# Weaving a norm and a router into the end of an attention stage: what a hand-ordered eight-core kernel does

## Chip, cores and metric

The kernel runs on all eight cores of one Trainium2 chip, each on its own data, with no exchange between them. The metric is the device time in microseconds of the slowest core. Engines are named PE (TensorE), DVE (VectorE), ACT (ScalarE), POOL (GpSimd) and SP (SyncE, which issues the transfers).

## What is computed

The input is x of 4 images, 128 channels, 32 by 32 pixels. Six blocks follow one another:

```python
x = x + window_attention_5x5(group_norm(x))       # stage 1
x = non_local_block(x)                            # stage 2: softmax attention over pooled keys,
                                                  #   then batch norm over all images, + x
t = tokens(x)                                     # [4, 1024, 128]
t = t + causal_attention(ln(t))                   # stage 3: 8 heads, width 128
t = t + moe(ln(t), 8 experts, top 2)              # experts 1: 128 -> 128 -> 128, gelu
t = t + mamba(ln(t))                              # stage 5
t = t + moe(ln(t), 8 experts, top 2)              # experts 2: 128 -> 512 -> 128, gelu
def ln(t): return (t - mean(t)) / sqrt(var(t) + 1e-5)     # over the 128 channels
def moe(t): # logits -> keep the two largest -> weights that sum to one -> sum of w_e * expert_e(t)
```

Two cores share an image, and each writes the results of one half, 512 tokens; both keep all 1024 tokens as far as experts 1. All arithmetic that decides a result is float32, or float32 split in a high and a low part.

## The kernel before

Everything stands with channels on the 128 partitions. Each engine has one queue of instructions, written out by hand as Python functions called in order (`stage1`, `stage2`, `norm`, `stage3`, `norm`, `experts1`, `norm`, `stage5`, `experts2`), and the engines wait for each other by semaphores. A product of two float32 matrices in the attention and the experts is three matmuls (`in_parts`, lines 307 to 311): high by low, low by high, high by high; `low` (line 303) makes the low part. `end_stage` is a barrier of four engines: each drains, raises `stage_end`, and waits until all have. In the queue of before it ends stage 2, the first norm, stage 3, `experts1` and `experts2`.

**Stage 2.** It has eight units (`NT`) of 512 queries. A unit is scores on PE, `maxima` on DVE (L1393), four `exps` on ACT, `invert` on DVE, normalising on POOL, transposes on PE, `copy_probT` shared by ACT and DVE, `weighted` on PE (L754), `copy_wy` on ACT (L1937), and `stats` on DVE (L1407) for the batch norm. DVE's loop runs maxima, invert, copy, statistics; ACT's runs exps, `copy_wy`, `copy_probT`. At the end come the aggregate, a square root, scale and shift, and the addition to x (L1438, in eight pieces). Twenty filler matmuls (`idle(20, 0)`) stand in PE's queue.

**A norm** of a tile of 512 tokens is: centring matmul in full float32 (L792), copy to `dev` (DVE) and square (ACT), variances by four narrow matmuls (L797), square root (ACT), reciprocal (DVE), a spread of the inverses over the partitions by four matmuls (L803), a product on DVE (L1477), and high and low parts.

**Stage 3** has 64 steps s (`TILES`), four for each of 16 units: 8 heads of the first 512 queries, then 8 heads of the second. In step s PE transposes the probabilities of s-3, makes the scores of s, and does a quarter of the weighted sum of s-7 (`PV_LAG`); seven steps drain the queue at the end. `made_at` adds projections, the last being the query piece of step 57. DVE does `maxima(s-1)`, `invert(s-2)`, `low_probT(s-3)`; ACT does `copy_probT(s-3)` and `exps(s-1)`; POOL normalises. Then DVE adds the heads (L1527) and mixes the two halves of `XO` by `side` (L1548, L1549), since on half of the cores the core's own half is the first. During the barrier ACT and POOL split the expert weights (`high_weights1`, `low_weights1`).

**Norm and experts 1.** A norm of both tiles follows, then logits (L822) and the router on DVE for both tiles at once (L1557 to L1578), and 16 units (2 tiles by 8 experts): `up` (three matmuls), gelu on ACT (L2083), `spread` of the expert's weight (L938), `weigh` on DVE (L1590), `high_h` on ACT (L2088), `low_h` on DVE, `down` (three matmuls). Seven `up`s (`EARLY1`) precede the turn of the router's weights (`turn_weights`), and `high_h` runs six units behind gelu (`HIGH_LAG`). **Experts 2** works likewise on 32 chunks; `EARLY2` is 6.

The transfers of the second part's weights are issued by SP after the barrier of stage 3.

## Time and profile before

| what | us |
|---|---|
| median of 3 runs | 585.5 |
| range of the runs | 584.25 to 585.64 |
| the profiled execution | 584.59 |
| its span, slowest core (core 0) | 582.8 |
| spans of the eight cores | 578.5 to 582.8 |
| PE, DVE, ACT, POOL busy on core 0 | 534.4, 397.8, 379.7, 195.7 |

The span runs from the first to the last instruction of one core; 1.8 us of the execution lie around it. Busy time says which engine is full on the average, not which one sets the end in a given stage: for that, one reads stretches and idle times. In the rows below a bracket at a row's end is the time that the engine stood idle just ahead of it and what released it.

### The profile page before, as it was taken

The page shows a single profiled execution, that of the slowest core. Times are in us where ns is not written, and L with a number is a line of the kernel's source. Part 1 is how long each engine was busy: PE and PEld are TensorE (multiplying, and loading weights), DVE is VectorE, ACT ScalarE, POOL GpSimd, SP SyncE. Part 2 cuts the span into 40 slices and gives each one's busy share as a digit, 9 for nine tenths or more (in the row PEclk, how much of TensorE's full clock was granted, in tenths as well). Part 3 has the DMA queues.
Part 4 walks back from the last instruction along what each step waited for, and adds up shares of the span by engine and source line. Part 5 has one row for each costly group of instructions (what it writes and reads, how often), then busy time and mean ns, then how long its engine had stood idle before and what let it go on. Part 6 is the DMA issues. An engine that isn't in the chain of part 4 may idle for free.

```text
span 582.8 us, 11540 instructions; the slowest of 8 cores (578.5 to 582.8 us)
## 1 busy us (share of the span) xinstructions
PE 534.4 (92%) x4316; PEld 421.3 (72%) x4346; DVE 397.8 (68%) x765; ACT 379.7 (65%) x825; POOL 195.7 (34%) x249
## 2 busy tenths in 40 slices
PE   3788999999998987999999999999999799898997
PEld 2677888888864553677788888888666488466885
DVE  3568798898964454576778666766366877647665
ACT  4357788778775565666767666556465566447996
POOL 3334565465632431022323322232552003600223
PEclk9979999999999899999999999999989899997999
DMA  8600000000000000000000000020291000000000
GB/s 202 216 1 3 1 3 3 2 2 2 3 6 9 5 1 1 0 2 1 1 2 2 1 0 1 1 76 0 79 267 42 0 2 1 1 1 1 1 1 18
DMA packets 7546, 14.02 MB, mean 24 GB/s; under 512 B 3948, under 2 KB 5700, under 8 KB 7108
## 3 DMA queue, kind: packets, MB, share of 16 engines
q1 hardware_dynamic: 7492, 13.29, 7.8%
q8 instruction: 35, 0.57, 0.4%
q14 instruction: 19, 0.16, 0.1%
HBM read 12.76 MB, written 0.26 MB: 22 GB/s over the span
## 4 chain that ended last, share of the span: by engine, by line
PE 64%; issue 10%; POOL 9%; ACT 8%; DVE 6%; DMA 1%; SPq 1%; PEld 1%; PEldq 1%; DVEq 0%; ACTq 0%; POOLq 0%
PE ps L309 11%; PE ps L310 10%; PE ps L311 10%; PE ps L873 6%; PE ps L676 3%; POOL qm L2244 3%; POOL prob L2252 3%; PE ps L642 3%; PE ps L663 2%; PE ps L754 2%; PE ps L653 2%; DMA wmaskf<-in_wmask 1%; ACT prob L1926 1%; PE ps L578 1%; PE ps L792 1%
## 5 line engine op out<-in xcount | busy, mean ns | idle before, releaser
L2306 POOL TENSOR_SCALAR prob<-prob,rsum 128x128 f32<-128x128 f32 (+3 forms) x64 | 47.9, 748 | 135.9 <-DVE rsum L1513 135.9
L305 DVE TENSOR_TENSOR pTl<-ps,pTh 128x512 fp32r<-128x512 f32 (+2 forms) x96 | 50.3, 552 | 48.1 <-ACT pTh L2049 48.0
L1876 ACT ACTIVATE od<-ps 32x256 f32<-32x256 f32 x128 | 47.9, 374 | 33.1 <-PE ps L676 32.0
L2049 ACT ACTIVATE pTh<-ps 128x512 fp32r<-128x512 f32 (+2 forms) x96 | 43.6, 489 | 26.2 <-PE ps L873 25.0
L2252 POOL TENSOR_TENSOR prob<-prob,sum 128x512 f32<-128x512 f32 x32 | 34.4, 1075 | 71.0 <-DVE sum L1349 71.0
L2040 ACT ACTIVATE prob<-ps,nmax 128x128 f32<-128x128 f32 (+3 forms) x64 | 47.5, 742 | 8.4 <-DVE nmax L1506 8.0
L1506 DVE TENSOR_REDUCE nmax<-ps 128x1 f32<-128x128 f32 (+3 forms) x64 | 47.9, 748 | 0.2 <-PE ps L863 0.2
L305 DVE TENSOR_TENSOR moe_hl<-moe_h,moe_hh 128x512 fp32r<-128x512 f32 x48 | 35.7, 746 | 16.5 <-ACT moe_hh L2112 14.6
L873 PE MATMUL ps<-ident,prob 128*128 128x128 f32 x288 | 43.1, 277 | 0.9 <-POOL prob L2306 0.8
L642 PE MATMUL ps<-k,qm 64*64 64x64 f32 x1024 | 38.3, 227 | 4.6 <-POOL qm L2244 0.4
L642 PEld LDWEIGHTS ps<-k,qm 64*64 64x64 f32 x1024 | 33.8, 140 | 11.5 <-issue 11.5
L873 PEld LDWEIGHTS ps<-ident,prob 128*128 128x128 f32 x288 | 33.2, 141 | 10.2 <-POOL prob L2306 6.5
L309 PE MATMUL ps<-pTl,vh 128*128 128x512 f32 (+1 forms) x96 | 37.5, 391 | 1.1 <-DVE pTl L305 1.1
L2244 POOL TENSOR_TENSOR qm<-q,hmask 128x512 f32<-128x512 f32 x32 | 33.9, 1061 | 13.4 <-ACT q L1851 9.0
L676 PE MATMUL ps<-probT,vw 64*128 64x128 f32 x512 | 38.1, 289 | 0.1
L309 PE MATMUL ps<-xl,qh 128*128 128x512 f32 (+2 forms) x96 | 37.5, 391 | 0.0
L676 PEld LDWEIGHTS ps<-probT,vw 64*128 64x128 f32 x512 | 32.1, 191 | 4.8 <-issue 2.3
L663 PE MATMUL ps<-w,xband 128*128 128x128 f32 x256 | 35.2, 282 | 0.0
L1340 DVE TENSOR_REDUCE max<-ps 128x8 f32<-128x512 f32 x32 | 21.9, 685 | 18.1 <-PE ps L642 17.6
L310 PE MATMUL ps<-xh,ql 128*128 128x512 f32 (+2 forms) x96 | 33.3, 347 | 0.0
L311 PE MATMUL ps<-pTh,vh 128*128 128x512 f32 (+1 forms) x96 | 33.3, 347 | 0.0
L311 PE MATMUL ps<-xh,qh 128*128 128x512 f32 (+2 forms) x96 | 33.3, 347 | 0.0
(351 smaller groups left out, 1443.6 us busy)
## 6 DMA issues: line engine op xcount, KB each, us to landing
moe_w<-in_moe_w SPq DMA_DIRECT2D x2, 2048.0 KB, 12.9
X<-in_x SPq DMA_DIRECT2D x4, 512.0 KB, 9.1
wqkvT<-in_wqkv SPq DMA_DIRECT2D x1, 1536.0 KB, 10.8
moe_w<-in_moe_w SPq DMA_DIRECT2D x2, 512.0 KB
wmaskf<-in_wmask SPq DMA_DIRECT2D x1, 768.0 KB, 7.1
cwb<-in_cwb SPq DMA_DIRECT2D x1, 640.0 KB, 5.1
self<-in_sel SPq DMA_DIRECT2D x1, 512.0 KB, 6.4
wproj<-in_wproj SPq DMA_DIRECT2D x1, 512.0 KB, 10.5
```

Source lines behind the costliest of these rows:

```text
L305: return eng.tensor_tensor(dst, whole, high.bitcast(F32), ALU.subtract)
L309: pe.matmul(dst, wh, xl, start=start, stop=False)
L310: pe.matmul(dst, wl, xh, start=False, stop=False)
L311: return pe.matmul(dst, wh, xh, start=False, stop=stop)
L642: mm = pe.matmul(ps[half, n % 2, s * KB:(s + 1) * KB].rearrange("p (x y) -> p x y", y=WIN), qm[half, n % 2, j, :, :].rearrange("p h q -> p ...
L676: mm = pe.matmul(ps[:, 4 + u, m * P:(m + 1) * P], vw[keys, n % 2, m, :], probT[keys, n % 2, m, :], start=True, stop=True)
L873: mm = pe.transpose(ps[:, 4 + bank, m * P:(m + 1) * P], prob_keys(s, first + m, 1), ident[:])
L1506: dve.tensor_reduce(nmax2[:, s % 8:s % 8 + 1], banks.rearrange("p b k -> p (b k)")[:, 0:(t + 1) * P], AX.X, ALU.max, negate=True).then_inc ...
L1876: ins = act.activation(od[r, n % 2, :, :, :].rearrange("p h s q -> p s h q"), own, ACT.Copy)
L2244: pool.tensor_tensor(qm[:, n % 2, :, :, :], q.unsqueeze(2).broadcast_to([P, NB, H0 // 2, QB]), hmask[:].unsqueeze(1).unsqueeze(3).broadcas ...
L2252: pool.tensor_tensor(pr, pr, sum0[:, n % 2, :].unsqueeze(2).broadcast_to([P, NB, KB]), ALU.mult)\
L2306: pool.tensor_scalar(pr, pr, rsum2[:, s % 4:s % 4 + 1], 1.0, ALU.mult, ALU.mult).then_inc(nm_done, 1)
```

## The change

It has four parts.

1. **Stage 2.** DVE's statistics of unit n-2 move from behind `copy_probT(n)` to between `maxima(n+1)` and `invert(n+1)`. ACT's `copy_wy(n-1)` moves behind `copy_probT(n)`. A one-element square root (`early_sqrt`) precedes the wait for the batch statistics. The barrier at stage 2's end goes; PE centres each half as soon as it is added (`bn_added`).
2. **Stage 3's end.** The norm, logits and router of the first tile are placed by hand in steps 50 to 66 of stage 3, all in PSUM bank 6 behind the last projections. The mixing by `side` is split so that only one DVE instruction stands behind the last weighted sum. The weight splits move into steps 60 to 65. The ten filler matmuls and the barrier go.
3. **Experts 1.** The router is now an object per tile. PE starts with four `up`s of tile 0, and tile 1's norm and router stand between the first units. `EARLY1` is 4, and `high_h` runs two units behind gelu. POOL adds `XN` to `XO` by halves. SP issues the next weights after the last weighted sum.
4. **Experts 2.** The turn of the router's weights moves from ahead of the loop to step 6, and ACT's copy of them likewise.

The core of the diff:

```diff
 # DVE, stage 2
                     if n + 1 < NT:
                         maxima(n + 1)
+                    if n >= 2:
+                        ins = stats(n - 2)
+                    if n + 1 < NT:
                         invert(n + 1)
                     if n < NT:
                         copy_probT(n)
-                    if n >= 2:
-                        ins = stats(n - 2)
...
-                end_stage(dve, k)
+                    if i % 4 == 3:
+                        ins.then_inc(bn_added, 1)
 # ACT, stage 2
+                    if n < NT:
+                        copy_probT(n)
                     if n >= 1:
                         copy_wy(n - 1)
-                    if n < NT:
-                        copy_probT(n)
+                early_sqrt()
                 act.wait_ge(bn_ready, 1)
 # PE, stage 3
+                    if s == 57:
+                        pe.wait_ge(std_done, 3)
                     if s < TILES:
                         for piece in made_at(s):
                             make(made)
                             made += 1
-                idle(10, 0)
-                end_stage(pe, k)
+                    if s == 54:
+                        pe.wait_ge(xo_done, 1)
+                        pe.wait_ge(pc_low, made)
+                        centred(0, BOTH[0], 6)
+                    if s == 56:
+                        pe.wait_ge(sq_done, 3)
+                        variances(0, 6)
+                    if s == 59:
+                        pe.wait_ge(pc_low, len(MADE))
+                        pe.wait_ge(rstd_ready, 3)
+                        spread_rows(6, rstd, 0).then_inc(rb_mm, 1)
+                    if s == 61:
+                        wait_loaded(pe, MOE1)
+                        pe.wait_ge(xn_done, 3)
+                        logits(moe1, BOTH[0], 6)
+                    if s == 66:
+                        turn_weights(moe1.routers[0], 6)
 # DVE, stage 3 (after low_probT and the pieces of step s)
+                    if s == 50:
+                        link(dve.tensor_scalar(XO[:, BOTH[1]], XO[:, BOTH[1]], bproj[:], side[:, 0:1], ALU.add, ALU.mult))
+                    if s == 52:
+                        dve.wait_ge(xo_done, 1)
+                        link(dve.scalar_tensor_tensor(XO[:, BOTH[1]], XO[:, BOTH[0]], side[:, 1:2], XO[:, BOTH[1]], ALU.mult, ALU.add))
+                    if s == 55:
+                        deviations(3, 0, 6)
+                        clear_rows(moe1.routers[0])
+                    if s == 58:
+                        dve.wait_ge(std_done, 3)
+                        dve.reciprocal(rstd[:, 0, :], nstd[:, 0, :]).then_inc(rstd_ready, 1)
+                    if s == 60:
+                        dve.wait_ge(rb_mm, 3)
+                        dve.tensor_tensor(XN[:, BOTH[0]], dev[:, 0, :], ps[:, 6, :], ALU.mult).then_inc(xn_done, 1)
+                    if s == 62:
+                        rank_experts(moe1, moe1.routers[0], 6)
+                    if s == 63:
+                        rank_pairs(moe1.routers[0])
+                    if s == 64:
+                        weigh_experts(moe1.routers[0])
 # ACT, stage 3
+                    if s == 55:
+                        squares(1, 0)
+                    if s == 56:
+                        early_sqrt()
+                        roots(3, 0, 6)
+                        act.activation(warm[:, 1:2], eps5[:], ACT.Exp)
+                    if s == 60:
+                        wait_loaded(act, MOE1)
+                        high_weights1(0)
+                    if s == 61:
+                        high_weights1(1)
+                    if s == 63:
+                        router_exps(moe1.routers[0])
+                        high_weights1(2)
+                    if s == 65:
+                        high_weights1(3)
+                early_sqrt()
+                act.wait_ge(sc_mm, TILES)
+                act.wait_ge(xn_done, 3)
+                act.activation(xh[:, BOTH[0]], XN[:, BOTH[0]], ACT.Copy).then_inc(xh_done, 1)
+                copy_weights(moe1.routers[0], 6)
 # PE, experts 1
-                for u in range(EARLY1):
-                    up(u)
-                pe.wait_ge(wp_ready, 1)
-                for t in range(m.tiles):
-                    turn_weights(m, t)
+                pe.wait_ge(ex_done, TILES)
+                up(0)
+                up(1)
+                pe.wait_ge(xo_done, 2)
+                centred(1, BOTH[1], 5)
+                up(2)
+                up(3)
+                pe.wait_ge(sq_done, 4)
+                variances(1, 6)
+                pe.wait_ge(std_done, 4)
                 spread(0)
                 spread(1)
+                pe.wait_ge(rstd_ready, 4)
+                spread_rows(5, rstd, 1).then_inc(rb_mm, 1)
                 biases(0)
 # in the loop over units: logits(m, BOTH[1], 5) at u == 0, turn_weights(m.routers[1], 5) at u == 5
 # ACT, experts 1
+                squares(2, 1)
+                roots(4, 1, 6)
+                for n in range(4):
+                    gelu(n)
+                high_h(0)
+                high_h(1)
+                router_exps(m.routers[1])
+                act.activation(warm[:, 1:2], eps5[:], ACT.Gelu)
+                gelu(4)
+                high_h(2)
+                act.wait_ge(xn_done, 4)
+                act.activation(xh[:, BOTH[1]], XN[:, BOTH[1]], ACT.Copy).then_inc(xh_done, 1)
+                for n in range(5, UNITS1):
+                    gelu(n)
+                    if n == E:
+                        copy_weights(m.routers[1], 5)
+                    high_h(n - 2)
 # DVE, experts 1: XN of tile 1 ahead of weigh(0); then in the loop over u
+                    if u == 0:
+                        rank_experts(m, router, 5)
+                    if u == 1:
+                        rank_pairs(router)
+                    if u == 2:
+                        weigh_experts(router)
+                    if u == 3:
+                        dve.wait_ge(xh_done, 4)
+                        low(dve, xl[:, x], XN[:, x], xh[:, x]).then_inc(xl_done, 1)
 # PE, experts 2
-                pe.wait_ge(wp_ready, 2)
-                turn_weights(m, 0)
-                pe.wait_ge(wT_out, moe1.tiles + 1)
                 for j in range(m.steps):
                     if j >= EARLY2:
                         up(j)
+                    if j == EARLY2:
+                        pe.wait_ge(wp_ready, 3)
+                        turn_weights(m.last, 6)
+                    if j == EARLY2 + 1:
+                        pe.wait_ge(wT_out, moe1.tiles + 1)
+                        spread(0)
```

## Rows read from the trace of the kernel before

**Rows 1.** Stretches of core 0: length, busy time and count per engine, granted PE clock, transfers.

```profile
241.24:413.85 172.61, 170.32 (x1025) 140.47 (x1026) 116.74 (x257) 112.21 (x262) 52.95 (x69) 1.00 0.02 7
...
413.85:424.25 10.40, 10.16 (x66) 7.37 (x65) 6.15 (x11) 4.47 (x8) 2.22 (x5) 1.00 0.51 134
...
424.25:435.43 11.18, 9.77 (x40) 6.57 (x40) 7.00 (x18) 7.48 (x13) 5.78 (x6) 0.89 0.94 273
...
435.43:465.41 29.98, 25.97 (x93) 17.22 (x92) 24.15 (x34) 17.88 (x30) 4.83 (x5) 0.93 0.11 40
```

**Rows 2.** Timeline of DVE in stage 2: start, length, line, operation, idle time before.

```profile
194.61 1.21 DVE L1393 TENSOR_REDUCE negmax<-ps 128x4 f32<-128x1024 f32 x1
...
198.78 1.23 DVE L1393 TENSOR_REDUCE negmax<-ps 128x4 f32<-128x1024 f32 x1 [0.20 <-PE ps L736]
...
202.00 0.18 DVE L1398 RECIPROCAL rsum<-sum 128x4 f32<-128x4 f32 x1 [2.00 <-ACT prob L1926]
...
202.69 0.68 DVE L1407 BATCH_NORM_STATS2 bst<-WY 128x6 f32<-128x512 f32 x1
...
203.29 1.21 DVE L1393 TENSOR_REDUCE negmax<-ps 128x4 f32<-128x1024 f32 x1
```

**Rows 3.** Timeline of PE and ACT at stage 2's end.

```profile
221.05 1.98 PE L754 MATMUL ps<-prob1T,gT 128*128 128x512 f32 x4 [1.63 <-ACT prob1T L1932]
...
227.44 1.28 ACT L1953 ACT_TABLE_LOAD   x1
```

**Rows 4.** Timeline of DVE and PE: batch norm's end, and the norms' matmuls.

```profile
230.69 1.94 DVE L1438 TENSOR_TENSOR XO<-X,WY 128x128 f32<-128x128 f32 x8 [0.88 <-ACT WY L1957]
...
232.71 1.98 PE L792 MATMUL ps<-XO,centre 128*128 128x512 f32 x4 [1.70 <-DVEq L439]
...
234.75 1.84 PE L797 MATMUL ps<-avg,sq 128*128 128x1 f32 x16
...
237.10 1.95 PE L803 MATMUL ps<-ident,rstd 128*128 128x128 f32 x16
...
422.44 1.95 PE L822 MATMUL ps<-moe_wg,XN 128*128 128x8 f32 x16
```

**Rows 5.** Stage 3's end: timelines of DVE and PE, one stretch of PE with transfers.

```profile
385.27 0.68 DVE L1494 SCALAR_TENSOR_TENSOR ql<-ps,qh 128x512 fp32r<-128x512 f32 x1
...
388.50:391.00 2.50, 2.50 (x18) 1.00 0.04 9
...
404.49 0.17 DVE L1513 RECIPROCAL rsum<-sum 128x1 f32<-128x1 f32 x1 [0.34 <-ACT prob L2040]
...
407.51 1.29 DVE L305 TENSOR_TENSOR pTl<-ps,pTh 128x512 fp32r<-128x512 f32 x2 [1.04 <-ACT pTh L2049]
...
408.94 0.47 PE L309 MATMUL ps<-pTl,vh 128*128 128x512 f32 x1 [1.07 <-DVE pTl L305]
```

**Rows 6.** From stage 3's last matmuls to the norm behind experts 1: PE and ACT.

```profile
413.68 2.33 PE L722 MATMUL ps<-identb 128*128 128x512 bf16 x10
...
425.55 1.28 ACT L2083 ACT_TABLE_LOAD   x1
...
426.84 4.15 ACT L2083 ACTIVATE moe_h<-ps,moe_b 128x512 f32<-128x512 f32 x7
...
435.43 0.63 PE L309 MATMUL ps<-moe_hl,moe_w2h 128*128 128x512 f32 x1
...
465.41 1.98 PE L792 MATMUL ps<-XO,centre 128*128 128x512 f32 x4 [0.20 <-DVEq L439]
```

**Rows 7.** DVE beside a busy POOL; experts 2: first and last of DVE's 14 router instructions; PE.

```profile
438.75 1.21 DVE L305 TENSOR_TENSOR moe_hl<-moe_h,moe_hh 128x512 fp32r<-128x512 f32 x1 [0.24 <-ACT moe_hh L2088]
...
529.05 0.18 DVE L1559 TENSOR_TENSOR moe_lg<-ps,moe_bg 128x32 f32<-128x32 f32 x1
...
532.39 0.19 DVE L1578 TENSOR_TENSOR moe_rows<-moe_w,moe_rows 128x32 bf16<-128x32 f32 x1
...
536.52 0.50 PE L990 MATMUL ps<-moe_wT,sel 128*128 128x512 f32 x1 [1.38 <-ACT moe_wT L2073]
```

More of the change, by code:

```diff
@@ L271, in __init__ @@
                     self.bg = sb_top(name + "_bg", [P, E])
-                self.lg = sb(name + "_lg", [P, cl, E], where=where)
-                self.top = sb(name + "_top", [P, cl], where=where)
-                self.ex = sb(name + "_ex", [P, cl, E], where=where)
-                self.rank = sb(name + "_rank", [P, cl, E], where=where)
-                self.w = sb(name + "_w", [P, cl, E], where=where)
-                self.rows = sb(name + "_rows", [P, cl, P], BF16, where=where)
-                self.wp = self.rows[:, :, 0:PARTS * E].rearrange("p c (j e) -> p c j e", e=E)
-                self.wT = sb(name + "_wT", [P, cl * P], F32R, where=where)
-                self.gt = sb(name + "_gt", [P, cl, E, E], where=where)
+                self.last = Router(name + "_last", sb, where, sum(b.tiles for b in before) + self.tiles - 1)
+                self.routers = [first_router, self.last] if self.first else [self.last]
                 held = 4 if self.first else 8
@@ L778, in stage2, with centred, variances, spread_rows @@
                 idle(20, 0)
-                end_stage(pe, k)
+            def centred(i, x, bank):
+                pe.matmul(ps[:, bank, :], centre[:], XO[:, x], start=True, stop=True).then_inc(mean_mm, 1)
+            def variances(i, bank):
+                for m in range(TT // P):
+                    mm = pe.matmul(ps[:, bank, m:m + 1], sq[:, i, m * P:(m + 1) * P], avg[:, 0:1], start=True, stop=True)
+                mm.then_inc(var_mm, 1)
+            def spread_rows(bank, inverses, i):
+                for m in range(TT // P):
+                    mm = pe.matmul(ps[:, bank, m * P:(m + 1) * P], inverses[:, i, m:m + 1].broadcast_to([P, P]), ident[:],
+                                   start=True, stop=True)
+                return mm
+            def logits(m, x, bank):
+                for c in range(TT // P):
+                    mm = pe.matmul(ps[:, bank, c * E:(c + 1) * E], XN[:, x.start + c * P:x.start + (c + 1) * P], m.wg[:],
+                                   start=True, stop=True)
+                mm.then_inc(lg_mm, 1)
+            def turn_weights(router, bank):
+                pe.wait_ge(wp_ready, router.number + 1)
+                for c in range(TT // P):
+                    mm = pe.transpose(ps[:, bank, :].bitcast(BF16)[:, c * P:(c + 1) * P], router.rows[:, c, :], identb[:])
+                mm.then_inc(wT_mm, 1)
             def norm(c, k, src, cols, rms=False, moe=None):
@@ L944, in biases @@
                     for j in range(PARTS):
[L945 removed]
+                        pe.matmul(ps[:, 4 + t, :], m.b2q[:, j, :], m.routers[t].wT[0:PARTS * E, :], start=(j == 0), stop=False)
                 def down(u):
@@ L989, in spread @@
                     wait(pe, cb_out, e - 1)
-                    pe.matmul(ps[:, 6 + e % 2, :], sel[:, e, :], m.wT[:], start=True, stop=True).then_inc(cb_mm, 1)
+                    pe.matmul(ps[:, 6 + e % 2, :], sel[:, e, :], m.last.wT[:], start=True, stop=True).then_inc(cb_mm, 1)
                 def down(j):
@@ L1473, in norm @@
                     if moe:
-                        dve.memset(moe.rows[:, :, PARTS * E:], 0.0)
+                        clear_rows(moe.last)
                     for i, x in enumerate(cols):
@@ L1580, in experts1 @@
             def experts1(m, k):
-                router(m, MOE1)
-                dve.wait_ge(xh_done, NORM_OUT[1] + 2)
-                low(dve, xl[:, m.cols[1]], XN[:, m.cols[1]], xh[:, m.cols[1]]).then_inc(xl_done, 1)
                 def weigh(u):
@@ L1617, in experts2 @@
             def experts2(m, k):
-                router(m, MOE2)
+                wait_loaded(dve, MOE2)
+                rank_experts(m, m.last, 7)
+                rank_pairs(m.last)
+                weigh_experts(m.last)
                 fc = m.chunks
@@ L1795, in stage5 @@
                 own_inverse(0)
-                dve.memset(moe2.rows[:, :, PARTS * E:], 0.0)
+                clear_rows(moe2.last)
                 own_deviations(1, 3)
@@ L2101, in experts2 @@
             def experts2(m, k):
-                router(m)
+                router_exps(m.last)
                 fc = m.chunks
```

248 lines of the change are left out of this document (138 added, 110 removed).

## The prediction

> **What bounds the kernel now.** I read four views in this order. First the busy time by stretch [rows 1]: in stage 3 PE works 170.3 of 172.6 us, so there every microsecond added to PE is a microsecond of the kernel, while DVE (116.7) and ACT (112.2) have about a third of their time free. Behind stage 3 no engine is full: in 413.85 to 424.25 PE's busy time is fillers and the norm's narrow matmuls, and DVE is busy 6.2 of 10.4 us. The stretch to the first `down` lasts another 11.2 us, again with no full engine, and from there to the next norm DVE is busy 24.2 of 30.0. So a chain of short waits sets the time behind stage 3. Then the timelines of DVE, PE and ACT at the three places of the change [rows 2 to 6].
>
> **Stage 2.** The maxima of units 2 and 3 start 4.17 us apart (194.61, 198.78), and the second waited 0.20 for PE's scores; the next pair, with statistics between, is 4.51 apart (198.78, 203.29) [rows 2]. DVE idles 2.00 us ahead of the reciprocal for ACT's exponentials [rows 2]: the statistics (0.68) fit there. PE's scores are late next, so a period falls to 4.17, not by the whole 0.68. The statistics delay four maxima (units 4 to 7): 4 x 0.34 = **-1.3**; bounds 0 and 4 x 0.68. ACT's reorder frees the last weighted sums, which waited 1.63 us for ACT's copy [rows 3], from one copy ahead of them; DVE's half of the copy is then late, so I take -0.15 for each of the last two, **-0.3** (0 to -1.2). The table load for the batch norm's root already runs ahead of its wait, at 227.44 for 1.28 us [rows 3], under the last statistics; `early_sqrt` only adds a one-element instruction behind it: **+0.2**. The additions to x are eight pieces in 1.94 us from 230.69, so the first half is there after 0.97, near 231.7; PE now centres only at 232.71 behind the barrier [rows 4]. The fillers end before. Both halves move by **-1.0** (0 to -1.5). Sum -2.4.
>
> **Stage 3, PE's extra work.** One tile is half of each norm row: centring 1.98/2, variances 1.84/2, spread of the inverse 1.95/2, logits 1.95/2 [rows 4] = **+3.9**, all inside a full PE. The turn of the weights falls into a wait of the tail: 0. At step 54 PE waits for the low part of the projection of step 53 before it may centre in bank 6. In step 58, of the same shape, that part ends at 385.95 [rows 5], and PE's step then ends near 385.6: **+0.4** (0 to 1).
>
> **Stage 3, DVE and ACT.** DVE gets 0.5 to 1.0 us in each of steps 50, 52, 55, 60, 62; it idles 1.0 to 1.3 us before most `low_probT`s [rows 5], and that hides them. ACT gets a square (0.6) in step 55 and in step 56 two table loads with one-element instructions and a root, 3.2 us, with PE's variances waited for between. Behind that stand `copy_probT(54)` and `exps(56)`: they come 1.2 us late against PE, and PE wants them two steps later. I cost this at 0; without that slack it is up to 2. The experts' weights are issued after the last projection, and by 388.50 their transfer is over (0.04 busy, 9 GB/s) [rows 5], some 3 us before ACT's step 60: 0. What the tail shows is DVE. The router of one tile is 14 instructions, 3.5 us (529.05 to 532.58 in the other router of this width) [rows 7]; its last eight, 1.6 us, stand in step 64 ahead of the last reciprocal. That waited 0.34 at 404.49 and starts POOL's last normalising, PE's last transposes, ACT's copy, DVE's low part at 407.51, and the weighted sum at 408.94, which waits for it [rows 5]. So 1.6 less 0.34 comes through: **+1.2** (0.5 to 3). Sum +5.5.
>
> **From stage 3's end to the next norm.** Before: fillers at 413.68, centring at 465.41 [rows 6], 51.7 us. After, with t = 0 where PE has finished the weighted sum, and by these lengths: matmul of 512 columns 0.235 (2.33/10), gelu 0.59 (4.15/7), table load 1.28 [rows 6], full-width DVE instruction 0.69 [rows 5], ACT copy 0.6, norm steps as above.
> - PE: `up` 0 and 1 to 1.4, centring to 2.3, `up` 2 and 3 to 3.8. Meanwhile DVE's copy to 3.1, the square to 3.8. PE's variances to 4.8, root at 5.2; spreads of weights, spread of the inverse to 6.7, biases to 7.4.
> - ACT: gelu's load 5.2 to 6.5, four gelus to 8.9, `high_h(0)` to 9.4; DVE's low part to 10.2; first `down` at **10.3**. It was at 435.43 - 413.68 = 21.8 [rows 6].
> - Then DVE has the second router: 0.6 + 1.4 + 1.6 us in units 0 to 2, and ACT an Exp and a Gelu load (to 12.9), and units 0 to 3 come 2.4 us apart: `down(3)` at 17.7, the low part of tile 1 at 18.2, `down(4)` at 19.5.
> - From there PE is full, 7 x 0.235 = 1.65 a unit, since `high_h` no longer waits behind the gelu of six units later; with the turn and biases, `down(11)` ends at 33.0.
> - Units 12 to 15 are DVE's (two instructions each, plus an addition and the convolution weights), last `down` near 39, the low convolution weights and the addition to 41.4, next centring at 41.5.
>
> That is -10.2. Two things are missing in it. POOL's bias chain now lies beside DVE's units 1 to 5; beside it a low part took 1.21 [rows 7] where others take 0.69: +0.7 (0 to 2). And PE's gaps of about 1 us between units may bring the half clock: before, 0.89 and 0.93 granted [rows 1] are 2.5 and 4.2 us at 1.2 GHz instead of 2.4. The gaps in 10 to 18 are longer, but there DVE sets the pace: +0.7 (0 to 2). Together **-8.8** (-5 to -10.5; -5 if every unit up to 4 takes 1 us more than worked out).
>
> Two rows weighed against a page. The load at 425.55 is followed by the gelu 1.29 us later [rows 6]: a switch costs 1.3. The Trainium skill (ScalarE: Activation LUTs, "What ACT_TABLE_LOAD costs") counts a drain of 1.38 besides, 2.66 in all for every switch, and its rule is to batch functions by table set, which speaks against a change that adds an Exp and a Gelu load between the units. By its figure the sum would be 2 x 1.38 = 2.8 higher; by the row it stays.
>
> **Experts 2.** PE waited 1.38 at 536.52 for ACT's copy of the turned weights [rows 7]. Now two `down`s run in that gap, but ACT's copy stands behind three more pairs of gelus (two of 0.59 each), so PE waits for it at step 7 instead, about as long: **-0.1** (+0.5 to -1.4).
>
> **Sum.** -1.3 -0.3 +0.2 -1.0 +3.9 +0.4 +1.2 -8.8 -0.1 = -5.8. The profiled execution took 584.59 (span 582.8), so 578.8. The median of the runs is 585.5, 0.9 above it, so I forecast **579.7**.
>
> SP's transfers for stage 5 and experts 2 start 2.4 us earlier against stage 3's end, into the first units; nothing but POOL's bias chain waits on them within 20 us, and that chain is needed only in stage 5.
>
> **Rivals.**
> - *The hand-over is worth less.* If the chain PE, ACT, DVE of units 0 to 4 is 1 us longer per unit, or the half clock falls on it, -8.8 becomes -5: net -2, **583.5**; with half of that, 581.6. For it: results of three in-order queues must meet in every unit. Against: before, the same units ran at 1.85 us with a longer chain. Chance 0.2.
> - *It is worth more.* The tail's wait and the clock allowance vanish and stage 2 gives 1 more: -9, **576.5**. Chance 0.15.
> - *A table switch costs twice its row on ACT's path*, as a drain of the engine that a busy ACT queue adds to the load, in units 1 and 2: 2 x 1.28 = +2.6, net -3.2, **582.3**. Against it stands the 1.29 from load to gelu [rows 6]. Chance 0.03. The Trainium skill (ScalarE: Activation LUTs, "What ACT_TABLE_LOAD costs") is where such a drain is stated.
> - *Slower: stage 3's last fourteen steps become DVE's and ACT's.* Place: steps 50 to 64. Price: DVE gets 0.5+0.8+0.9+0.2+0.7+3.5 = 6.6 us and ACT 6.4 (square, loads, root, weight splits). If the steps' idle time doesn't hide them, since `low_probT` and `exps` wait in order behind them, PE pays up to 13 instead of 1.2: net +6, **591.5**. It decides from 7 us of such stall. For it: only 0.1 to 0.3 us between DVE's low part and PE's next transposes in the tail. Against: a third of both queues is idle [rows 1]. Chance 0.08.
> - *No change*: half of that stall, and the first rival's 1 us per unit. **585.5**. Chance 0.08.
> - The forecast, 577.5 to 581.8: 0.46.
>
> **Range and chances.** The outer fifth goes to the last two named cases and the far end of the better one: 575.5 to 583.8. A change under 0.3% (1.8 us) can't be told from none. Of the first rival 0.03 lies above 583.7, so: faster 0.81, same 0.10, slower 0.09.
>
> **What would show it.** Right: maxima of stage 2 at 4.2 us throughout; first centring 1 us behind the first four additions; stage 3 about 5.5 us longer, with PE's waits only at step 54 (0.4) and before the last unit (2.2 instead of 1.07); first `down` 10 us behind stage 3's end; units 5 to 11 at 1.65; next centring 42 to 43 us behind stage 3's end. Wrong: waits of PE on probabilities in steps 56 to 60 (ACT's loads), a clock under 1.00 in stage 3's tail, or units 0 to 4 over 3 us each.

## The result, and the profile after

The changed kernel takes 579.3 us (median of 8 runs; lowest 577.9), beside 585.4 of the kernel before in the same session. The ratio is 0.9904, 95% interval 0.988 to 0.9928: faster by 5.6 us, which is 1%: small, but clear of the noise. The medians are over all eight runs; the ratio and the mean spans below leave out runs in which the cores of one half of the chip ran visibly longer at a lower clock (605.6 and 642.3 here), and this is why 5.6 is not the plain difference of the medians. A second session gave 0.9914 (0.9885 to 0.9944). The profiled execution took 579.67 us with a span of 577.9, on core 6; the cores lie between 573.1 and 577.9.

The slowest of eight cores is a noisy measure, since the cores reach stage 2 up to 4 us apart. Two further measures are used below. One is the mean of the eight spans, averaged over runs: 580.2 us before (34 runs, standard error 0.1) and 575.1 after (11 runs, 0.2), so -5.1. The other is the length of each stretch of the trace, as the median of the eight cores:

| stretch | before | after | change | predicted |
|---|---|---|---|---|
| fourth maxima of stage 2 to stage 3 (core 0) | 42.46 | 39.57 | -2.9 | -2.4 |
| stage 3 | 172.43 | 177.97 | +5.5 | +5.5 |
| stage 3's end to the next norm's centring | 51.07 | 43.92 | -7.2 (core 0: -7.7) | -8.8 |
| that centring to experts 2's first `up` | 63.60 | 62.78 | -0.8 | 0 |
| experts 2's first `up` to the end | 53.60 | 53.62 | 0.0 | -0.1 |

**Stage 2.** DVE on core 6 of the changed kernel; columns as in [rows 2].

```profile
202.98 0.18 DVE L1463 RECIPROCAL rsum<-sum 128x4 f32<-128x4 f32 x1 [1.40 <-ACT prob L2042]
203.66 1.22 DVE L1458 TENSOR_REDUCE negmax<-ps 128x4 f32<-128x1024 f32 x1
204.80 0.68 DVE L1472 BATCH_NORM_STATS2 bst<-WY 128x6 f32<-128x512 f32 x1
...
207.79 1.22 DVE L1458 TENSOR_REDUCE negmax<-ps 128x4 f32<-128x1024 f32 x1
...
211.70 1.22 DVE L1458 TENSOR_REDUCE negmax<-ps 128x4 f32<-128x1024 f32 x1
...
229.62 1.94 DVE L1504 TENSOR_TENSOR XO<-X,WY 128x128 f32<-128x128 f32 x8 [0.88 <-ACT WY L2074]
```

The statistics stand inside DVE's wait for ACT's exponentials, which fell from 2.00 [rows 2] to 1.40. The maxima come 4.13 and 3.91 us apart by turns, where they were 4.51 apart; no wait for PE stands ahead of them. PE's centring follows the additions to x directly:

```profile
230.81 1.95 PE L832 MATMUL ps<-XO,centre 128*128 128x512 f32 x4 [0.96 <-DVE XO L1504]
```

It begins 1.19 us after the first addition, where it began 2.02 after it in [rows 4].

**Stage 3.** PE on core 6: these are its only waits in the last 47 us of the stage. The stretch is full at full clock: 174.14 us busy in 177.97, granted 1.00 (second fence). As in [rows 1], a row gives the stretch and its length; then busy time and number of instructions of PE, of PE's weight loads, of DVE, of ACT and of POOL; then the granted clock, the DMA share and GB/s.

```profile
370.74 1.10 PE L790 MATMUL ps<-XO,centre 128*128 128x512 f32 x2 [0.34 <-DVE ql L1569]
406.38 0.98 PE L913 MATMUL ps<-ident,prob 128*128 128x128 f32 x7 [0.31 <-POOL prob L2459]
409.73 1.09 PE L913 MATMUL ps<-ident,prob 128*128 128x128 f32 x8 [1.14 <-POOL prob L2459]
412.55 0.47 PE L318 MATMUL ps<-pTl,vh 128*128 128x512 f32 x1 [0.84 <-DVE pTl L314]
```

```profile
239.32:417.29 177.97, 174.14 (x1055) 143.71 (x1055) 123.46 (x278) 117.25 (x271) 55.09 (x73) 1.00 0.02 7
417.29:427.69 10.40, 9.45 (x49) 6.96 (x49) 4.53 (x10) 5.97 (x10) 2.77 (x3) 1.00 0.60 166
427.69:461.40 33.71, 28.26 (x105) 18.25 (x106) 28.39 (x48) 23.05 (x38) 8.44 (x9) 0.95 0.35 116
461.40:524.30 62.90, 58.37 (x550) 44.55 (x551) 40.27 (x91) 34.64 (x71) 16.23 (x20) 0.98 0.00 1
```

The wait at step 54 is 0.34. Nothing waits between 376 and 404, where ACT's two loads of step 56 lie. The tail has 2.29 us of waits instead of the 1.07 of [rows 5].

**The handover.** With t = 0 at 417.29, the first `down` comes at 427.69, that is at 10.40; before, it came 21.14 us behind stage 3's end (21.75 on core 0). Of the stretch to the next centring, the prediction's 51.7 before was core 0's; four of the eight cores had 50.5, and this is why the median fell by 7.2 and core 0 by 7.7. Here ACT, then DVE with POOL beside it, on core 6:

```profile
427.36 1.28 ACT L2210 ACT_TABLE_LOAD   x1
428.65 0.23 ACT L2210 ACTIVATE moe_last_ex<-moe_last_w 128x32 f32<-128x32 f32 x1
428.90 1.28 ACT L2237 ACT_TABLE_LOAD   x1
430.19 0.20 ACT L2237 ACTIVATE warm<-eps 128x1 f32<-128x1 f32 x1
```

```profile
427.46 0.18 DVE L1652 COPY moe_last_lg<-ps 128x32 f32<-128x32 f32 x1
...
429.27 0.67 DVE L1664 TENSOR_TENSOR moe_last_gt<-moe_last_lg 128x256 f32<-128x256 f32 x1
429.97 0.90 DVE L1665 TENSOR_TENSOR moe_last_gt<-moe_last_gt,tie 128x256 f32<-128x256 f32 x1
430.91 0.42 DVE L1666 TENSOR_REDUCE moe_last_rank<-moe_last_gt 128x32 f32<-128x256 f32 x1
...
434.57 0.68 DVE L1688 TENSOR_TENSOR moe_h<-ps,moe_h 128x512 f32<-128x512 f32 x1
435.17 0.98 DVE L314 TENSOR_TENSOR moe_hl<-moe_h,moe_hh 128x512 fp32r<-128x512 f32 x1
436.07 1.28 DVE L314 TENSOR_TENSOR xl<-XN,xh 128x512 fp32r<-128x512 f32 x1
```

```profile
427.48 0.45 POOL L2472 CAST cbp<-cb 128x320 bf16<-128x320 f32 x1 [1.15 <-DMA hsel<-in_hsel]
...
435.68 1.12 POOL L2481 TENSOR_TENSOR cbr<-cb,cbp 128x320 fp32r<-128x320 f32 x1
```

The `down`s of this core start at 10.40, 12.11, 15.42, 18.92, 21.41, 23.41 and so on, so units 1 to 3 (unit n runs from `down(n)` to `down(n+1)`) are 3.3, 3.5 and 2.5 us long instead of 2.4 each. DVE is the engine that has no pause there, and its instructions are longer than their own length while POOL's bias chain runs.

### The profile page after: what moved, and what is told of

Its sections match the earlier page's. It is cut to its first block, busy times and chain, and to the rows that moved or that the text cites. A ratio compares the mean times of both kernels' runs of the same rounds, so it can differ in the third digit from the quotient of the medians.

```text
span 577.9 us, 11561 instructions; the slowest of 8 cores (573.1 to 577.9 us)
## 1 busy us (share of the span) xinstructions
PE 533.0 (92%) x4332; PEld 416.5 (72%) x4332; DVE 400.3 (69%) x780; ACT 384.3 (67%) x832; POOL 196.1 (34%) x250
## 4 chain that ended last, share of the span: by engine, by line
PE 74%; DVE 11%; ACT 7%; issue 3%; POOL 1%; DMA 1%; SPq 1%; PEldq 1%; PEld 0%; DVEq 0%; ACTq 0%; POOLq 0%
PE ps L318 11%; PE ps L319 10%; PE ps L320 10%; PE ps L684 6%; PE ps L650 6%; PE ps L913 5%; PE ps L671 4%; PE ps L661 3%; PE ps L762 3%; DMA wmaskf<-in_wmask 1%; PE ps L619 1%; PE ps L647 1%; PE ps L744 1%; PE ps L586 1%; DVE pTl L314 1%
```

## The experiments

All ran beside the kernel before. "Mean span" is the second measure above; the kernel before has 580.2 and the changed one 575.1.

| run | what | ratio to before (95%) | mean span, us (error) |
|---|---|---|---|
| s2_alone | part 1 alone | 0.9933 (0.9892 to 0.9974) | 576.6 (0.4) |
| s2_old | all but part 1 | 0.996 (0.9935 to 0.9984) | 578.1 (0.2) |
| turn_old | all but part 4 | 0.9908 (0.9874 to 0.9943) | 574.9 (0.1) |
| weigh_late | router's last eight instructions behind stage 3's tail | 0.9894 (0.9849 to 0.9939) | 574.1 (0.3) |
| bias_late | POOL's bias chain behind the fifth `down` | 0.9912 (0.989 to 0.9934) | 573.8 (0.2) |
| both_late | both of these | 0.9887 (0.9869 to 0.9905) | 573.0 (0.2), with both_again |
| tables_units | a further Exp and Gelu load in the units | 0.998 (0.9963 to 0.9997) | 578.1 (0.2) |
| tables_s56 | a further Sqrt and Exp load in step 56 | one time, 583.0 | 579.0 (one run) |
| barrier3 | the barrier behind stage 3 put back | 0.9946 (0.9921 to 0.9971) | 575.8 (0.1) |
| after_again | the changed kernel | 0.9914 (0.9885 to 0.9944) | 574.8 (0.2) |
| both_again | as both_late | 0.9873 (0.9835 to 0.9911) | 572.7 (0.3) |

### Part 1 alone, and all but part 1

s2_alone is the kernel before with part 1: these lines of DVE's queue, and beside them ACT's two copies exchanged, the early root, PE's centring by halves, and no barrier. s2_old is the changed kernel with all of this as it was before; DVE still counts up `bn_added` there, and the barrier stands behind it.

```diff
                     if n + 1 < NT:
                         maxima(n + 1)
+                    if n >= 2:
+                        ins = stats(n - 2)
+                    if n + 1 < NT:
                         invert(n + 1)
                     if n < NT:
                         copy_probT(n)
-                    if n >= 2:
-                        ins = stats(n - 2)
...
-                end_stage(dve, k)
+                    if i % 4 == 3:
+                        ins.then_inc(bn_added, 1)
```

> The kernel before with part 1 alone (statistics ahead of invert, ACT's two copies exchanged, early root, no barrier behind stage 2, centring by halves). The prediction's sum for it is -2.4 us, so a ratio to before near 0.996; the two traces put fillers plus centring 2.3 to 3.1 us earlier, so I expect -2.4 to -3. Rival: the barrier also kept the queues of stage 3's start together, and without it stage 3's first steps give part of it back: -1 us or less, with the stretch from the norm's centring to stage 3 longer than 8.5 us.

> The changed kernel with part 1 undone (orders, root and barrier of stage 2 as before). If the parts add up, it stands 2.4 to 3 us above the changed kernel and 3 to 3.4 below the one before (ratio to before 0.994 to 0.995). If part 1 only helps in company with the others (the earlier start of the second half's transfers, say), the two single runs do not add to the whole 5.6.

In s2_alone the mean span fell by 3.6 us (error 0.4); leaving part 1 out of the changed kernel costs 3.0 (0.3). The traces say 2.9 both times: the last five maxima 3.91 and 4.12 apart in s2_alone, 4.51 and 4.49 in s2_old; fillers to centring 5.45 in s2_alone, 6.20 in s2_old; centring to stage 3 8.51 and 8.53. The rival of s2_alone falls with that last pair. s2_old missed one of its two expectations: it lies 3.0 above the changed kernel, as expected, but only 2.1 below the kernel before (ratio 0.996, where 0.994 to 0.995 was expected). Parts 1 and 2 to 3 add up: -3.6 and -2.1 make -5.7 (error 0.5), beside -5.1 measured for the whole.

### The last router's turn

```diff
+                pe.wait_ge(wp_ready, 3)
+                turn_weights(m.last, 6)
+                pe.wait_ge(wT_out, moe1.tiles + 1)
                 for j in range(m.steps):
                     if j >= EARLY2:
                         up(j)
-                    if j == EARLY2:
-                        pe.wait_ge(wp_ready, 3)
-                        turn_weights(m.last, 6)
```

> The changed kernel with part 4 undone: the last router's weights are turned ahead of experts 2's loop, and ACT's copy stands where it stood. The prediction gave part 4 -0.1 us; the stretch from experts 2's first product to the end is 53.62 us in both traces, so I expect the changed kernel's time within 0.3 us (ratio to before 0.990). Rival: the changed handover made the old place worse, as the router now ends at another time: 1 us slower than the changed kernel, seen as a wait of more than 1.4 us ahead of the first spread.

The time is the changed kernel's within the error, and experts 2 takes 53.59 us here, 53.62 there. First turn_old, then the changed kernel, PE on core 0 in experts 2:

```profile
526.60 0.50 PE L1053 MATMUL ps<-moe_last_wT,sel 128*128 128x512 f32 x1 [1.36 <-ACT moe_last_wT L2212]
```

```profile
534.67 0.73 PE L1053 MATMUL ps<-moe_last_wT,sel 128*128 128x512 f32 x2 [0.67 <-ACT moe_last_wT L2215]
```

The wait for ACT's copy moved and, on this core, halved; over the eight cores it is 1.1 to 1.6 in turn_old and 0.15 to 1.55 in the changed kernel. The end did not come earlier. The second spread of the weights starts 11.14 to 11.16 us behind experts 2's first `up` in the kernel before, in turn_old, and on six of the eight cores of the changed one (11.22 and 11.55 on the others). On this core ACT is what holds the start back in both. In turn_old it runs its gelus, with the copy of the weights among them at 6.64, with no pause up to 9.6 us; in the changed kernel the copy stands at 10.06, behind 14 gelu instructions with no pause between them. Moving the copy within this full queue moves PE's wait and shortens nothing.

### The router ahead of the last reciprocal

```diff
 # DVE, stage 3
-                    if s == 64:
-                        weigh_experts(moe1.routers[0])
+                weigh_experts(moe1.routers[0])      # behind the loop
                 x = BOTH[0]
 # PE: turn_weights(m.routers[0], 6) from step 66 to between up(0) and up(1)
```

> The changed kernel with the first router's last eight DVE instructions (weigh_experts) moved from step 64 to behind the last low_probT, and its turn on PE put between the first two up products. The prediction charged their old place +1.2 us in stage 3's tail. If that holds, stage 3 shortens from 177.97 to about 176.8, the last reciprocal comes some 1.5 us earlier, and the handover pays at most 0.3: net -0.9 to -1.2 against the changed kernel. Rival: the tail is set by another chain (POOL's normalising, ACT's copy), and stage 3 shortens by less than 0.4. Second rival: DVE's eight instructions now delay the copy of the centred values of tile 1, and the handover gives the whole 1.2 back.

Stage 3 took 176.99 us on the median core instead of 177.97, and the handover 44.2 instead of 43.9, its first `down` at 10.76 instead of 10.40: net -0.7, and by mean spans -0.7 against turn_old in the same session (error 0.3). DVE in stage 3's tail, the changed kernel (core 6) and then weigh_late (core 0):

```profile
405.16 1.02 DVE L314 TENSOR_TENSOR pTl<-ps,pTh 128x512 fp32r<-128x512 f32 x2
406.10 0.26 DVE L1671 SCALAR_TENSOR_TENSOR moe_first_ex<-moe_first_rank,moe_first_ex 128x32 f32<-128x32 f32 x1
...
406.83 0.78 DVE L1675 TENSOR_TENSOR moe_first_rows<-moe_first_ex,moe_first_top 128x32 bf16<-128x32 f32 x1
...
408.30 0.16 DVE L1588 RECIPROCAL rsum<-sum 128x1 f32<-128x1 f32 x1
```

```profile
401.94 1.02 DVE L314 TENSOR_TENSOR pTl<-ps,pTh 128x512 fp32r<-128x512 f32 x2
403.30 0.16 DVE L1588 RECIPROCAL rsum<-sum 128x1 f32<-128x1 f32 x1 [0.35 <-ACT prob L2161]
```

From the two low parts to the reciprocal it is 3.14 us in the one and 1.36 in the other. Of these 1.8 PE got 1.0 back. PE's wait of 1.14 for POOL's probabilities fell to 0.14, the one of 0.3 for POOL stayed, and the last, for DVE's low part, grew from 0.84 to 1.09; 0.2 of PE's own work, the turn, left the stage besides. So the term was real, and about as large as forecast (1.2). The net of 0.7 is short of the 0.9 to 1.2 expected, as the handover paid 0.3.

### POOL's bias chain

```diff
                 wait_loaded(pool, MAMBA)
+                pool.wait_ge(dn_mm, 5)
                 link(pool.tensor_copy(cbp[:, 0, :], cb[:]))
```

> The changed kernel with POOL's bias chain held back until PE has finished the fifth down, so that it lies beside units 5 and later, where PE is full, instead of beside units 1 to 4. Theory: units 1 to 3 took 3.3, 3.5 and 2.5 us instead of the 2.4 worked out because DVE's instructions are longer beside POOL (low parts 0.98 and 1.28 where others take 0.69, the first instructions of the router 0.67 and 0.90). Then units 1 to 3 fall to 2.4 to 2.6 each, the next centring comes 1.0 to 1.9 us earlier (43.92 to about 42.5 behind stage 3's end), and the low parts in units 1 to 3 read 0.69 again. Rival: the units are long because three in-order queues meet there (Exp and Gelu loads, the router ahead of weigh), whatever POOL does: less than 0.3 us. Second rival: what is gained is lost in units 5 to 8, where POOL now lies: those units read more than 1.66.

The next centring came at 42.27 on seven of eight cores (42.82 on the eighth), 1.65 before the changed kernel's median. The `down`s start at 10.40, 12.11, 14.98, 17.72, 19.61: units 1 to 3 at 2.87, 2.74 and 1.89, in sum 7.50 where the changed kernel has 9.30 (core 6). From the first `down` to the fifth it is 9.2 us, as the prediction had it (10.3 to 19.5), and 11.0 in the changed kernel. Two of the three units miss the range expected for each, one above and one below; the sum is what DVE's list gives. DVE on core 0 of bias_late:

```profile
426.16 0.68 DVE L314 TENSOR_TENSOR moe_hl<-moe_h,moe_hh 128x512 fp32r<-128x512 f32 x1
426.75 0.42 DVE L1664 TENSOR_TENSOR moe_last_gt<-moe_last_lg 128x256 f32<-128x256 f32 x1
427.21 0.42 DVE L1665 TENSOR_TENSOR moe_last_gt<-moe_last_gt,tie 128x256 f32<-128x256 f32 x1
...
431.81 0.68 DVE L314 TENSOR_TENSOR moe_hl<-moe_h,moe_hh 128x512 fp32r<-128x512 f32 x1
432.41 0.68 DVE L314 TENSOR_TENSOR xl<-XN,xh 128x512 fp32r<-128x512 f32 x1
```

0.67, 0.90, 0.98 and 1.28 of the changed kernel have become 0.42, 0.42, 0.68 and 0.68. The chain now lies beside units 4 to 8, and these are as long as in the changed kernel (2.02, 1.80, 2.72, 1.74, 1.72; there 2.00, 1.80, 2.71, 1.74, 1.63), since PE sets the pace there. Both rivals fall. The ratio, which goes by the slowest core, doesn't show the gain (0.9912, beside 0.9904 and 0.9914 of the changed kernel). It rests on the stretch and on the mean span, which is 1.3 us lower (error 0.3) than the changed kernel's in other sessions; the kernel before had 580.1 in this one and 580.2 over all.

### Both moves

> Both moves together: the first router's last eight instructions behind the last low_probT, and POOL's bias chain behind the fifth down. The former alone gave stage 3 -1.0 and the handover +0.3 (core spans 0.7 lower in the mean than with the same tail as the changed kernel). If the two are independent, this one stands 0.7 plus what bias_late gives, 1.7 to 2.6 us, below the changed kernel: ratio to before 0.986 to 0.988. Rival: the eight instructions now fall ahead of DVE's first unit, which the bias chain's absence also speeds, and PE's variances or the square root become late instead: less than the sum by 0.5 or more.

> The kernel with both moves (the first router's last eight instructions behind the last low_probT, POOL's bias chain behind the fifth down), beside the changed kernel on one chip. By its stretches it is 1.0 shorter in stage 3 and 1.3 in the handover: 2.3 us below the changed kernel, ratio to before 0.986 to 0.987. Rival: the spread of the cores at stage 2's start (some 4 us) decides the slowest core, and the runs show 1 us or less.

Stage 3 is 176.99 us and the next centring at 42.6 in both sessions, so 1.0 and 1.3 us less. The ratios are 0.9887 and 0.9873, the mean span 573.0 over seven runs: 2.1 us below the changed kernel (error 0.3), 7.3 below the one before. In the second session, with the changed kernel on the same chip, the mean spans are 572.7 and 574.8. The ratios end a little short of the 0.986 to 0.987 expected. This is the fastest version measured.

### A further pair of table loads

tables_units adds, behind the one-element Gelu ahead of `gelu(4)`:

```diff
                 act.activation(warm[:, 1:2], eps5[:], ACT.Gelu)
+                act.activation(warm[:, 2:3], eps5[:], ACT.Exp)
+                act.activation(warm[:, 3:4], eps5[:], ACT.Gelu)
```

> The changed kernel with one more pair of one-element Exp and Gelu behind the Gelu load ahead of unit 4's gelu. The profile rows price a load at 1.28 plus 0.12 for the one-element instruction, so 2.8 for the pair; ACT is on the path of units 1 to 4, so the last of these units and the next centring come 2.0 to 2.8 us later (43.92 to 46 to 46.7). Rival (a switch costs its load and a drain of the same size or more): 5.2 to 5.7 us later. Second rival: DVE's router hides it (its fourteen instructions are as long as ACT's two loads): below 1 us.

The next centring came 2.7 us later (46.62 against 43.92), the mean span rose by 3.0 (error 0.3), and unit 1 went from 3.28 to 6.24 us. ACT, core 0:

```profile
427.14 1.28 ACT L2210 ACT_TABLE_LOAD   x1
428.43 0.23 ACT L2210 ACTIVATE moe_last_ex<-moe_last_w 128x32 f32<-128x32 f32 x1
428.68 1.28 ACT L2237 ACT_TABLE_LOAD   x1
429.97 0.20 ACT L2237 ACTIVATE warm<-eps 128x1 f32<-128x1 f32 x1
430.18 1.28 ACT L2238 ACT_TABLE_LOAD   x1
431.47 0.20 ACT L2238 ACTIVATE warm<-eps 128x1 f32<-128x1 f32 x1
431.68 1.28 ACT L2239 ACT_TABLE_LOAD   x1
```

The loads start 1.50 to 1.54 us apart, each with its one-element instruction: a switch costs 1.3 to 1.5 here, and two cost 2.7 to 3.0. The rival of 5.2 to 5.7 falls. Part of the 2.7 may be the clock's: between the first `down` and the sixth PE is granted 0.78 to 0.90 on the eight cores here and 1.00 in the changed kernel. The Trainium skill (ScalarE: Activation LUTs, "What ACT_TABLE_LOAD costs") gives 1.28 for the load, and the trace agrees; the 1.38 of drain that it adds to each switch does not show in this queue.

tables_s56 adds the same kind of pair in stage 3:

```diff
                         act.activation(warm[:, 1:2], eps5[:], ACT.Exp)
+                        act.activation(warm[:, 2:3], eps5[:], ACT.Sqrt)
+                        act.activation(warm[:, 3:4], eps5[:], ACT.Exp)
```

> The changed kernel with one more pair of one-element Sqrt and Exp behind the Exp load of step 56 in stage 3. I costed the 3.2 us that ACT gets there at nothing, as PE asks for its results two steps later; in the trace DVE then waits 3.28 us for ACT, and PE does not wait at all between 376 and 404. If that is a full 2 steps of slack, 2.8 us more still cost less than 0.5 (stage 3 length 178.0 to 178.5). If the slack had been all but used up (DVE's low part 0.3 us ahead of PE's next transposes), stage 3 grows by 2.3 to 2.8, with a wait of PE on the low probabilities at 384. My estimate is in the second case, 2.5.

Stage 3 took 181.97 us, 4.0 more, on all eight cores (181.89 to 182.10). I had expected 2.5, so this is a miss on the size. First the changed kernel, then tables_s56, both core 0, PE around step 57:

```profile
382.63 1.03 PE L913 MATMUL ps<-ident,prob 128*128 128x128 f32 x8
383.43 0.48 PE L318 MATMUL ps<-xl,qh 128*128 128x512 f32 x1
383.74 0.39 PE L319 MATMUL ps<-xh,ql 128*128 128x512 f32 x1
...
384.73 0.23 PE L903 MATMUL ps<-cmask,identb 128*128 128x128 bf16 x1
```

```profile
385.11 1.94 PE L913 MATMUL ps<-ident,prob 128*128 128x128 f32 x8 [2.24 <-DVE pTl L314]
386.70 0.77 PE L318 MATMUL ps<-xl,qh 128*128 128x512 f32 x1
387.27 0.63 PE L319 MATMUL ps<-xh,ql 128*128 128x512 f32 x1
...
388.71 0.23 PE L903 MATMUL ps<-cmask,identb 128*128 128x128 bf16 x1
```

The pair takes 3.0 us of ACT. PE starts its transposes 2.48 us later (0.08 of which the core was late already), so the cover was 0.6 us. From there to the mask of the same step it is 3.60 us instead of 2.10: a further 1.5, at a granted clock of 0.73 in 382 to 388, the level of 1.2 GHz for part of it. Waiting and clock make 3.9 of the 4.0, and both show on all eight cores.

### The barrier

```diff
 # in each of the four queues, between stage 3 and experts 1
+                end_stage(pe, k - 1)
                 pe.wait_ge(ex_done, TILES)
                 up(0)
```

> The changed kernel with the barrier of four engines put back between stage 3 and experts 1, and nothing else. The question is how much of the handover's gain (51.07 to 43.92 us) was the barrier and how much the weave. In the changed kernel PE starts its up products in the moment in which its weighted sum ends, and DVE's addition to x ends 0.95 later. With the barrier, up 0 and 1 (1.46 us) start only behind that addition and the exchange of semaphores, near 1.3, and the centring behind them at 2.8 instead of 1.46: the first down comes 1.2 to 1.6 later, and so does the next centring (45.1 to 45.6 behind stage 3's end). Rival: the barrier was most of the gain, and the handover falls back to 48 or more. Second rival: nothing, since units 1 to 3 are DVE's and take up a late start: under 0.4.

> The changed kernel itself, unaltered, on the chip of the other two, so that they can be set against it directly. Its stretches should repeat: stage 3 at 177.97, the next centring 43.9 behind stage 3's end, experts 2 to the end 53.6; ratio to before 0.990.

PE started `up(0)` 1.05 us late, behind a wait of 0.89; the first `down` came at 11.62 or 12.23 on the cores, where the changed kernel has 10.40 or 11.02, so 1.2 later. The next centring came at 44.48, 0.6 later than in the first profile of the changed kernel and 0.7 later than in after_again (43.78). The mean span rose by 0.7 (error 0.2). Cores with the same pattern of units keep the whole 1.2: of the five with the first `down` at 12.23 to 12.25, four reach the centring at 44.35 to 44.39, and of the four of after_again with 11.00 to 11.02, three reach it at 43.12 to 43.16. The medians move by less, because the pattern differs from core to core. So the barrier is worth 0.6 to 1.2 of the handover's 7.2 us. It lies below the 45.1 to 45.6 expected, and both rivals fall. The rest of the gain is of the other parts together (the weave, the fillers gone, the shorter lag of `high_h`, the first `up`s ahead); no run takes them apart. after_again repeated its stretches: 177.98, 43.78, 53.61.

## Why the prediction was right, and where it was not

The forecast was 579.7, and 579.3 was measured. The mechanism held in stage 2, stage 3 and up to the first `down`, but that the sum is this near is in part luck. The handover fell short by 1.1 us (core 0; 1.6 by the median), and this was made up by 0.5 more in stage 2 and by 0.8 in stage 5, which the forecast held at nothing and whose cause is open.

- **Stage 2, the step "PE's scores are late next, so a period falls to 4.17": undersized.** The periods are 4.13 and 3.91, in the mean 4.02, and no wait for PE stands ahead of the maxima. I read the 0.20 in one row [rows 2] as the next limit; DVE's own list with its wait for ACT is the limit. Four periods gave 1.9, not 1.3. The end of stage 2 gave 0.2 for ACT's order (last maxima to fillers 9.77 to 9.55) where I had 0.3, and root and barrier together 0.7 where I had 0.8. Sum -2.9 instead of -2.4.
- **Stage 3: +5.5, as worked out.** PE's busy time in the stage went from 170.2 to 174.1, so 4.0 (rounded) of extra work where I had 3.9. The wait at step 54 was 0.34 (0.4 forecast), and the tail's waits grew from 1.07 to 2.29, the 1.2 forecast; weigh_late gives 1.0 of it back. The loads at step 56 cost nothing, as costed, but tables_s56 shows that only 0.6 us of cover was left. My reason, that PE wants the results two steps later, promised more.
- **The handover to the first `down`: 10.40 for 10.3.**
- **The step "beside it a low part took 1.21 where others take 0.69: +0.7" was the mis-sized term.** I priced one longer instruction. bias_late measures 1.65, since six of DVE's instructions and more meet POOL's chain (0.67, 0.90, 0.43, 0.41, 0.98 and 1.28 on core 6), and DVE is what sets units 1 to 3. The term's upper bound of 2 held.
- **The clock allowance of 0.7 was put in the wrong place, and was needed only in part.** In this profile the granted clock is 1.00 on every core up to the thirteenth `down`, so also in the gaps that the allowance was made for. In the last units five of eight cores lose clock (core 6: 0.68 in 456.0 to 461.4). From the thirteenth `down` to the centring it is 7.52 us on the three cores with the full clock and on core 1, 7.65 to 7.69 on three of the others, and 8.05 on core 2: 0 to 0.5 us. In after_again three cores lose clock inside the units (last section).
- **The later units took 0.8 more than the sum.** bias_late shows it without POOL's chain: the fifth `down` at 19.61 (19.5 forecast), the twelfth over at 33.7 (33.0), the last at 39.4 (39), the centring at 42.27 (41.5). PE never waits from the fifth to the twelfth, so its own work there was sized too low; at the end DVE's last low parts wait 0.47 for ACT's copy of the convolution weights, which I had left out. So the stretch is -7.7 instead of -8.8 on core 0.
- **Experts 2: 0.0 for -0.1.** The wait went from 1.38 [rows 7] to 0.67 on core 0, and the end did not move, since ACT's queue is full up to its copy of the weights at 10.06.
- **Outside the change, 0.8 us came from stage 5.** Before, six of eight cores took 63.4 to 63.8 and two 62.9; after, 62.6 to 63.2. On core 0 the last 13 us have a granted clock of 0.86 before and 0.90 after, on core 1 before 1.00. s2_alone, with the old handover, lies between (63.13). Why fewer cores lose clock there is open.

**The rivals.** The table switch at double cost falls by tables_units. Slower by stage 3's last steps did not happen: PE waits only at step 54 and in the tail. That the handover be worth less has a part of the truth: 1.1 us of the 3.8 it needed, and units 1 and 2 did go over 3 us (3.3 and 3.5), which the prediction had named as a sign of being wrong. That it be worth more failed for the sum, but stage 2 gave half of the extra microsecond which that rival had.

## What to carry to other kernels

Ask of an engine that is off the critical path what it runs beside, not only when it is needed: the bias chain was wanted only in stage 5, and it took 1.65 us, by the stretch, from the one stretch where DVE had no pause; one wait put it where PE set the pace. A step that is costed at nothing deserves a run with the same step doubled, which gives the cover left in microseconds (0.6 here, where a third of ACT's time was free). And work that stands ahead of the last link of a chain in its queue is paid for, while behind that link most of it is hidden: moving 1.8 us of it gave 1.0 and cost 0.3.

## What the runs showed of the hardware

**DVE beside POOL.** In all eight cores, in the first 25 us of the units, DVE's product with one input in PSUM (L1688) took 0.68 or 0.69, alone (78 single instructions) and beside POOL's instructions (24). The low parts, with two inputs in SBUF, took 0.67 to 0.69 alone (76) and 0.68 to 1.30 beside POOL (27); `xl` took 1.28 each time that POOL was busy beside it (5) and 0.68 otherwise (3). The two instructions on 128x256 took up to 1.01 instead of 0.42, some of the router's on 128x32 up to 0.77 instead of 0.18 (one of these, L1678, has one input), while the reduction with one input (L1666) stayed at 0.42 in all eight. Two engines that share one way to SBUF, one waiting until the other's instruction is over, would look like this: on core 0 of after_again a low part starts 0.03 us behind POOL's instruction and takes 1.31:

```profile
423.16 1.31 DVE L314 TENSOR_TENSOR moe_hl<-moe_h,moe_hh 128x512 fp32r<-128x512 f32 x1 [0.68 <-ACT moe_hh L2228]
```

```profile
423.13 0.79 POOL L2473 TENSOR_TENSOR cb<-cb,cbp 128x320 f32<-128x320 f32 x1
```

Waiting for the 0.76 left of POOL's instruction and then working 0.68 would be 1.44; with POOL's spans being rough, 1.31 is near it. The Trainium skill (SBUF — State Buffer, "SBUF: two separate sides") describes this as an exclusive lock, held for the whole instruction, between GpSimd and a VectorE instruction with two SBUF inputs or in a two-port mode; the rows agree in part. The exemption of L1688, which reads only one input from SBUF, is there in all 24. But on core 6 of the changed kernel a low part at 431.97 takes 0.68, although POOL's bfloat16 instruction of 1.4 us (L2479) began at 431.93; the long ones (0.98, 1.28 to 1.31) lie beside POOL's float32 instructions with two inputs (L2473, L2480, L2481). So what counts on POOL's side isn't shown here.

**The same program lands in a few distinct times.** In after_again the next centring lies 43.11 to 43.17 us behind stage 3's end on three cores, at 45.13 on two, and at 43.63, 43.92 and 44.51 on the others. On core 0 (43.14) POOL's chain started without a wait, on core 1 (43.92) it waited 0.92 for a transfer, and it met other instructions of DVE. With the chain out of the way, in bias_late, seven of eight cores agree within 0.03.

The chain's start alone doesn't sort the cores. Core 2 (45.13) has nearly the same wait of POOL as core 1 (0.86) and the same lengths of DVE's instructions, but its PE is granted 0.77 between the first `down` and the sixth, where core 1 has 1.00. Both rows are the same matmul, core 1 first; 0.63 is the length at 1.2 GHz:

```profile
425.47 0.39 PE L319 MATMUL ps<-moe_hh,moe_w2l 128*128 128x512 f32 x1
```

```profile
425.52 0.63 PE L319 MATMUL ps<-moe_hh,moe_w2l 128*128 128x512 f32 x1
```

The lower clock costs core 2 the 1.2 us. In both_late four of eight cores have 0.85 in the same units and still reach the centring within 0.25 of the others (42.62 to 42.87), with DVE setting the pace.

**A wait of PE is paid twice.** 2.24 us without work, in a full stage, were followed by a stretch at the lower clock that cost a further 1.5 us, on all eight cores (tables_s56). The waits of 0.3 to 1.14 in the tail of the changed kernel show a granted clock of 1.00.
